# A new static order, 14 warming matmuls and all softmax quarters on GpSimd in a four-layer graph kernel

## The chip, the cores and the metric

The kernel runs on the 8 cores of one Trainium2 chip (trn2), cores 0 to 3 on one die and 4 to 7 on the other. Every core runs the same program on its own 16 of the 128 graphs; there is no traffic between cores. The metric is the device time in microseconds of the slowest core. Lower is better.

## The reference

128 graphs of 128 nodes with 256 features pass through four residual layers; the weights are the same for all graphs:

```python
h = relu(layernorm(x)); x = x + L0(h, adj)      # diffusion over three hops
h = relu(layernorm(x)); x = x + L1(h, adj)      # graph attention
h = relu(layernorm(x)); x = x + L2(h, adj)      # three GCN layers
h = relu(layernorm(x)); x = x + L3(h, mask, adj, adj)

L0: Xw = h@Wv + bv;  e = leaky_relu(Xw@aw_j + (Xw@aw_i)^T + ab);  T = adj*exp(e), rows normalised
    relu(h@Wk0 + (T h)@Wk1 + (T T h)@Wk2 + biases)
L1: Wh = h@W;  softmax over rows of where(adj > 0.5, leaky_relu(Wh1 + Wh2^T), -9e15);  elu(att @ Wh)
L2: relu(adj (h@W1) + b1);  relu(adj (.@W2) + b2);  adj (.@W3) + b3
L3: 8 heads of 64: softmax(q k^T * 64**-0.5, masked)*0.33 + 0.33*adj + 0.33*exp(-adj), times v, @W_out + b_out
```

## The kernel before

**The work.** A core takes its 16 graphs as 8 pairs, n = 1 to 8. A pair passes through the four layers in some hundred small steps, and each step is a helper function with the pair as argument. Weights are split into a high and a low part of type float32r, and a product is the sum of three matmuls: high by high, high by low, low by high. ACT makes the high part (`high_part`), DVE the low one (`low_part`).

**The order.** Each engine has its own list of calls, written out by hand: one for the DMA queue of SP, one for GpSimd (POOL), ACT (scalar), DVE (vector) and PE (tensor). An engine goes through its list in order and stops at a call until the semaphores that the call waits for have come. `upto(name, n)` is the semaphore count that says that step `name` of pair n is done; `again(engine, name, n, k)` waits until the step of pair n - k is done, so that a buffer can be used again; `free(after)` does the same for a PSUM bank, and the names in a PE call, `f_hop0(1, sup2=1)`, are the steps that must have read the bank before. The table BANK gives each product of each pair one of the 8 PSUM banks.

**The steps that the text speaks of.** `load_x`, `load_weight` and others (L266 to L299) issue the loads on SP. `f_stats0` and `f_apply0` (L958, L971) normalise x on DVE, with the power of the variance made on GpSimd by `power` (L365). `f_transpose0` (L1574) transposes the normalised pair on PE, `f_h0` splits it. `biases`, `attention_constant`, `attention0` and `attention1` are one-time products of PE: the sums of bias rows, a constant, and two attention columns that are added to weights k2 (l0_wk[2]) and w1 (l1_w). `keep_clock(count)` issues matmuls of 512 columns on a zero tile `warm` whose result nobody reads. The hop product `f_hop2_hi` and `f_hop2_lo` of pair n multiplies the pair by k2, and `f_sup2` copies the result, `sup`, out. From it come the logits (`f_logits0`, L1670), on DVE the transition matrix (`f_transition`, tile `edge`, L1030 to L1039), its transposes (`f_trans_T`, L1692), and the two sums `f_agg1` and `f_agg0`, which are added to the products `f_hop1` and `f_hop0`. `f_hops` and `f_x1` finish the first layer. In the second, `f_wh_logits` (tile wh_logits, L1076), `f_logits1` (L1731), `f_maxima1` and `f_att1` (tile `edge`, L1093) lead to `f_attend1`. `y_lo` (L1122) makes the low parts of the third layer's results.

In the last layer the scores of a pair fall into four quarters q (two graphs by two sets of four heads). DVE makes the masked maxima (`s_max`, L1158), ACT the exponentials and their sums (`s_exps`, L679), DVE the reciprocals (`s_rsum`, L1164). The exponentials, 128x512 in area_a, are then multiplied by the reciprocals: for quarters 0 and 2 on GpSimd (`probs`, L407), for quarters 1 and 3 on DVE (`s_probs`, L1168). PE transposes the quarter (`s_transpose_p`, L1863), DVE adds the bias `bias_T` (`s_at`, L1175), and `s_attend` and `s_project` end the pair. The helper of PE's matmuls is `mm` (L1560), so most of PE's rows have that line.

```python
            def probs(q, n):
                gp.wait_ge(*upto(f"inv_exps{q}", n))
                gp.tensor_tensor(half(exps, q), half(exps, q), half(inv_exps, q).unsqueeze(2).broadcast_to([P, HALF, N]), ALU.mult)\
                    .then_inc(sem[f"attn{q}"], 1)
```

Of the kernel before, what the change touches and what calls it, by code (L numbers as in the profile page):

```python
# [4 lines left out]
def build(nc, x, adj, adj_t, nodemask, att_cols, l0_wv_t, l0_wk, l0_bk, l1_w, l1_w_t,  # L5
# [28 lines left out]
    WARM_UP = 4  # L34
# [3 lines left out]
    with ctx:  # L38
# [96 lines left out]
        def as_chunks(area, start, width):  # L135
# [14 lines left out]
            "bias": ((0, 1),),  # L150
            "att0": (2,),
            "T_h0": (7, 0, 7, 6, 2, 4, 0, 5),
            "attc": (1,),
# [5 lines left out]
            "TRANS_T": (7, 0, 7, 7, 3, 5, 5, 6),  # L159
# [3 lines left out]
            "H_PRIME": (6, 3, 6, 1, 0, 4, 2, 7),  # L163
            "ZT": (2, 0, 7, 6, 5, 6, 4, 1),
            "Y1": (6, 0, 0, 1, 3, 1, 2, 1),
            "SUP_A": (2, 6, 1, 1, 6, 5, 6, 0),
            "Y2": (4, 2, 6, 3, 7, 0, 6, 6),
            "SUP_B": (6, 4, 3, 3, 2, 5, 3, 2),
            "OUT": (2, 4, 6, 3, 5, 3, 7, 5),
# [91 lines left out]
        def _(sp):  # L261
# [49 lines left out]
            load_weight("k2")  # L311
            load_w1_t()
            load_weight("w1")
            load_weight("k0")
            load_x(2)
            load_adj(1)
            load_adj_t(1)
            load_weight("g1")
            load_x(3)
            load_adj(2)  # L320
            load_weight("g2")
            load_weight("wq")
# [34 lines left out]
        def _(gp):  # L357
# [113 lines left out]
            x3_bias(4)
            x2_bias(6)
            power(3, 5)
            probs(0, 4)
            probs(2, 4)
            power(1, 8)
            distance(6)
            masks(6)
            power(2, 7)
            x2_bias(7)  # L480
            bias(6)
            x3_bias(5)
            probs(2, 5)
            probs(0, 5)
            power(3, 6)
            x2_bias(8)
            power(2, 8)
            masks(7)
            distance(7)
            bias(7)  # L490
            probs(0, 6)
            probs(2, 6)
            x3_bias(6)
            masks(8)
            distance(8)
            power(3, 7)
            x3_bias(7)
            power(3, 8)
            bias(8)
            probs(0, 7)  # L500
            probs(2, 7)
            probs(0, 8)
            probs(2, 8)
            x3_bias(8)

        @block.scalar
        def _(act):
# [189 lines left out]
            f_exp0(1)  # L697
            high_part("g1", D)
            f_trans_T(1)
            f_h0(2)  # L700
            f_agg1(1)
            high_part("g2", D)
# [3 lines left out]
            f_h0(3)  # L706
            high_part("wq", INNER)
# [3 lines left out]
            high_part("g3", D)  # L711
            f_agg1(2)
            f_sup2(3)
            f_row_logit(3)
            high_part("wv", INNER)
            f_exp_adj(1)
            f_exp0(3)
            f_logits1(1)
            f_wh(1)
            f_h0(4)  # L720
            f_exp1(1)
            f_trans_T(3)
# [228 lines left out]
        def _(dve):  # L951
# [182 lines left out]
            def s_stats3(n):  # L1134
                norm_stats(3, x3, n)
# [1134 lines left out]
```

## Time and profile before

| | |
|---|---|
| time, median of 3 runs | 305.43 us (305.1 to 305.77) |
| the profiled execution's own time | 306.96 us |
| its span on the slowest core, core 1 | 305.0 us (cores: 301.3 to 305.0) |
| PE, matmul | 296.2 us, 97% of the span, 2426 instructions |
| PE, weight load | 274.2 us, 90% |
| DVE | 237.9 us, 78% |
| ACT | 193.5 us, 63% |
| POOL (GpSimd) | 88.2 us, 29% |
| DMA | 11.49 MB; the 16 engines mostly idle after the first 15% of the span |

Busy times of engines overlap; a share is one of the core's span. "Idle before" in a row is the time that the engine stood still just before the group, and the name behind it is what ended it. PEld is PE's weight load, which runs beside the matmuls. A matmul's end is modelled, so its start and the next start tell more than its duration. A matmul of plain float32 is two instructions in the trace.

### The profile page before, as it was taken

The numbers are of one execution on the slowest core, as the hardware profiler recorded it, in microseconds if no ns is written. First come the engines' busy times: TensorE is split into PE (matmuls) and PEld (weight loads), VectorE is DVE, ScalarE is ACT, GpSimd is POOL, SyncE is SP. The second block draws the span as 40 slices with busy tenths as digits, with TensorE's granted clock in tenths as the row PEclk, the third lists the DMA queues.
The fourth block names the chain that finished last, engine by engine and source line by source line (L and its number), as shares of the span: only waits on it lengthen the run. The fifth ranks groups of instructions, "written<-read, shape, count | busy, mean of one in ns | idle before, by whom it ended". The sixth has DMA issues, their size and how long they took to land.

```text
span 305.0 us, 7287 instructions; the slowest of 8 cores (301.3 to 305.0 us)
## 1 busy us (share of the span) xinstructions
PE 296.2 (97%) x2426; PEld 274.2 (90%) x2426; DVE 237.9 (78%) x889; ACT 193.5 (63%) x630; POOL 88.2 (29%) x114
## 2 busy tenths in 40 slices
PE   8898989999999999999999999999999999999995
PEld 3696979898999999999999999999999999999895
DVE  1549999999997797799889745787897878547984
ACT  2235777477885697568368676584685796428671
POOL 1101112214363181023603420244350535122021
PEclk9999999999999999999999999999999999999999
DMA  4970652101120000010001000100010001010002
GB/s 91 273 239 3 184 91 55 52 3 40 31 53 3 2 18 2 0 56 0 19 0 38 1 2 0 46 9 2 3 35 2 2 0 35 2 38 0 2 0 73
DMA packets 14895, 11.49 MB, mean 38 GB/s; under 512 B 2949, under 2 KB 13962, under 8 KB 14858
## 3 DMA queue, kind: packets, MB, share of 16 engines
q1 hardware_dynamic: 14858, 11.03, 13.2%
q8 instruction: 20, 0.33, 0.5%
q14 instruction: 17, 0.14, 0.2%
HBM read 8.93 MB, written 2.10 MB: 36 GB/s over the span
## 4 chain that ended last, share of the span: by engine, by line
PE 87%; DMA 5%; DVE 4%; ACT 1%; issue 1%; SPq 1%; POOL 0%; DVEq 0%; ACTq 0%
PE ps L1560 78%; PE ps L1863 5%; PE ps L1574 3%; DMA area_a<-l_wqkv 2%; DMA x<-x 2%; DVE stats L958 1%; DVE hn L971 1%; PE ps L1731 1%; PE ps L1670 0%; PE ps L1692 0%; ACT ps L550 0%; DVE h_lo L982 0%; POOL rstd L365 0%; ACT wv_hi L509 0%; DVE edge L1030 0%
## 5 line engine op out<-in xcount | busy, mean ns | idle before, releaser
L679 ACT ACTIVATE area_a<-ps,row_max 128x128 f32<-128x128 f32 x128 | 45.6, 393 | 14.7 <-DVE row_max L1158 14.6
L365 POOL TENSOR_TENSOR rstd<-veps,expo 128x2 f32<-128x2 f32 x32 | 24.4, 765 | 81.6 <-DVE veps L966 81.4
L1158 DVE CUSTOM_DVE_ANT_0 ps<-penalty,ps 128x128 f32<-128x128 f32 x128 | 32.7, 324 | 3.9 <-PE ps L1560 3.8
L679 ACT ACTIVATION_READ_ACCUMULATOR area_a<-ps,row_max 128x1 f32 x128 | 29.7, 232 | 0.0
L407 POOL TENSOR_TENSOR area_a<-area_a,inv_exps 128x512 f32<-128x512 f32 x16 | 17.4, 1090 | 40.2 <-DVE inv_exps L1164 39.9
L1560 PE MATMUL ps<-k_lo,h_hi 128*128 128x256 f32 (+1 forms) x96 | 27.9, 300 | 0.0
L1560 PE MATMUL ps<-k_hi,h_hi 128*128 128x256 f32 (+1 forms) x96 | 27.2, 292 | 0.0
L403 POOL TENSOR_TENSOR x_biased<-x,bias_rows 128x512 f32<-128x512 f32 x8 | 10.5, 1318 | 55.8 <-DVE x L1189 55.5
L958 DVE BATCH_NORM_STATS2 stats<-x 128x6 f32<-128x256 f32 x64 | 23.9, 414 | 2.8 <-DMA x<-x 2.6
L1560 PE MATMUL ps<-k_hi,h_lo 128*128 128x256 f32 (+1 forms) x96 | 25.2, 307 | 0.0
L1175 DVE TENSOR_TENSOR area_b<-ps,bias_T 128x512 f32<-128x512 f32 x32 | 21.2, 685 | 3.7 <-PE ps L1863 3.6
L982 DVE SCALAR_TENSOR_TENSOR h_lo<-ps,h_hi 128x512 fp32r<-128x512 f32 x24 | 16.5, 687 | 7.3 <-ACT h_hi L651 5.0
L1560 PEld LDWEIGHTS ps<-k_lo,h_hi 128*128 128x128 f32 x96 | 19.3, 201 | 0.2
L1122 DVE TENSOR_TENSOR y_lo<-y,y_hi 128x256 fp32r<-128x256 f32 x32 | 15.9, 534 | 4.5 <-ACT y L630 4.4
L971 DVE TENSOR_SCALAR hn<-x,mv,rstd 128x256 f32<-128x256 f32 x48 | 18.2, 426 | 1.3 <-POOL rstd L365 0.9
L1560 PEld LDWEIGHTS ps<-k_hi,h_hi 128*128 128x128 f32 x96 | 19.2, 200 | 0.1
L1863 PE MATMUL ps<-ident,area_a 128*128 128x128 f32 x128 | 18.2, 274 | 0.0
L1158 DVE DVE_READ_ACCUMULATOR2_ANT row_max<- 128x1 f32 x128 | 18.1, 141 | 0.0
L1560 PEld LDWEIGHTS ps<-k_hi,h_lo 128*128 128x128 f32 x96 | 17.6, 202 | 0.4 <-DVE zt_lo L1115 0.2
L1560 PE MATMUL ps<-g_lo,y_hi 128*128 128x256 f32 x64 | 16.7, 293 | 0.0
L1560 PE MATMUL ps<-area_c 64*128 64x128 f32 x256 | 16.4, 278 | 0.1
L1560 PE MATMUL ps<-wout_lo,ot_hi 128*128 128x256 f32 x64 | 16.5, 292 | 0.0
(168 smaller groups left out, 945.6 us busy)
## 6 DMA issues: line engine op xcount, KB each, us to landing
x<-x SPq DMA_DIRECT2D x8, 256.0 KB, 5.3
out_x<-x SPq DMA_DIRECT2D x8, 256.0 KB, 2.2
area_a<-l_wqkv SPq DMA_DIRECT2D x3, 512.0 KB, 8.8
adj_ij<-adj SPq DMA_DIRECT2D x8, 128.0 KB, 4.3
adj_ji<-adj_t SPq DMA_DIRECT2D x8, 128.0 KB, 3.0
area_b<-l_wk SPq DMA_DIRECT2D x3, 256.0 KB, 7.5
area_c<-l_w SPq DMA_DIRECT2D x2, 256.0 KB, 7.1
area_c<-l_wout SPq DMA_DIRECT2D x1, 512.0 KB, 7.2
```

The costliest lines, as they stand in the source:

```text
L365: gp.tensor_tensor(rstd[k][n % 2][:, :], veps[k][n % 2][:, :], expo[:, :], ALU.pow).then_inc(sem[f"rstd{k}"], 1)
L403: gp.tensor_tensor(x3_biased[:, :, :], x3[:, :, :], per_graph(bout_bc), ALU.add).then_inc(sem["x3_biased"], 1)
L407: gp.tensor_tensor(half(exps, q), half(exps, q), half(inv_exps, q).unsqueeze(2).broadcast_to([P, HALF, N]), ALU.mult)\
L679: e = act.activation(half(exps, q)[:, i, :], bank(f"dots{q}", n)[:, i * N:(i + 1) * N], ACT.Exp, bias=half(row_max, q)[:, i:i + 1], scale= ...
L958: b = dve.bn_stats(stats[k][s][:, g, :], src[:, g, :])
L971: dve.tensor_scalar(hn[k][:, g, :], src[:, g, :], mv[k][n % 2][:, g, 0:1], rstd[k][n % 2][:, g:g + 1], ALU.subtract, ALU.mult).then_inc(se ...
L982: dve.scalar_tensor_tensor(low[:, :, :, :].rearrange("p c g n -> p (c g n)"), full, 0.0, high[:, :, :, :].bitcast(fp32).rearrange("p c g n ...
L1122: dve.tensor_tensor(ys[layer][1][:, c, :], y_raw[layer][:, c, :], ys[layer][0][:, c, :].bitcast(fp32), ALU.subtract).then_inc(sem[f"y{laye ...
L1158: last = dve.tensor_tensor_reduce(out=scores, in0=penalty[n % 2][:, q // 2, :], in1=scores, scale=1.0, scalar=CAP, op0=ALU.add, op1=ALU.mi ...
L1175: dve.tensor_tensor(half(attn_T, q), bank(f"PROBS_T{q}", n).rearrange("p (h n) -> p h n", n=N), bias_T[n % 2][:, q // 2, :].unsqueeze(1).b ...
L1560: return pe.matmul(o, lhsT, rhs, start=start, stop=stop, skip_group_check=True)
L1863: last = pe.transpose(bank(f"PROBS_T{q}", n)[:, i * N:(i + 1) * N], half(exps, q)[:, i, :], ident[:, :])
```

## The change

The program computes the same thing. All five lists of calls are reordered, and with them the BANK table; four things stand out.

- *The loads.* x(1) and the columns now come first, then the bias rows, x(2), the transposed Wv and the weights k2, k0, k1. Adjacency, masks and the weights of later layers are reordered too.
- *The head of PE's list.* 14 warming matmuls instead of 4 at the start, then the transposes of pair 1 at once; biases, constant and attention0 follow, 3 warming matmuls, and the hop. attention1 moves behind the first transition, which also loses its 4 warming matmuls.
- *The fill.* The hop of pair 3 moves ahead of the second product of pair 2, the transposes of pairs 2 and 3 move up, and the steps of later pairs come earlier against those of earlier ones.
- *The probabilities.* All four quarters of every pair are multiplied on GpSimd; the 16 calls of `s_probs` leave DVE's list. `masks` of GpSimd gets one more wait, for bias_T of two pairs earlier.

```diff
-    WARM_UP = 4
+    WARM_UP = 14
...
-            "T_h0": (7, 0, 7, 6, 2, 4, 0, 5),
+            "T_h0": (0, 3, 1, 0, 1, 3, 6, 5),
...
+            load_x(1)
+            load_columns()
             load_bias_rows()
-            load_columns()
-            load_weight("k1")
-            load_x(1)
+            load_x(2)
             load_wv_t()
             load_weight("k2")
-            load_w1_t()
-            load_weight("w1")
             load_weight("k0")
-            load_x(2)
+            load_weight("k1")
             load_adj(1)
...
                 for q in range(4):
                     again(gp, f"row_max{q}", n, 2)
+                again(gp, "bias_T", n, 2)
...
             bias(8)
             probs(0, 7)
             probs(2, 7)
+            probs(3, 7)
+            probs(1, 7)
             probs(0, 8)
             probs(2, 8)
+            probs(1, 8)
+            probs(3, 8)
             x3_bias(8)
...
             s_rsum(1, 7)
-            s_probs(1, 7)
-            s_rsum(3, 7)
-            s_probs(3, 7)
...
             pe.wait_ge(sem["const_set"], 1)
             keep_clock(WARM_UP)
             pe.wait_ge(sem["const_set"], 3)
+            f_transpose0(1)
             biases()
-            keep_clock(8)
+            attention_constant()
             attention0()
-            f_transpose0(1)
-            attention_constant(bias_rows=1)
-            attention1()
-            f_hop2_hi(1, att0=1)
+            keep_clock(3)
+            f_hop2_hi(1, bias_rows=1)
             f_hop2_lo(1)
-            f_hop1(1)
-            f_logits0(1, att1_cols=1)
-            f_hop0(1, sup2=1)
-            keep_clock(4)
-            f_trans_T(1, h0_lo=1)
-            f_transpose0(2, bias_rows=1)
-            f_agg1(1)
-            f_hop2_hi(2, sup2=1)
-            f_agg0(1)
+            f_transpose0(2, bias_rows=1)
+            keep_clock(1)
+            f_logits0(1, c0=1)
+            f_hop1(1, sup2=1)
+            f_hop0(1)
+            f_trans_T(1, sup2=1)
+            attention1(att0=1)
+            f_transpose0(3, trans_T=1)
+            f_hop2_hi(2, h0_lo=1)
+            f_agg1(1)
             f_hop2_lo(2)
-            f_logits0(2, h0_lo=2)
+            f_agg0(1)
+            f_logits0(2, h0_lo=3)
```

**PE, from the start of its list to the first hop matmul.** The rows are PE's instructions; warm is the warming tile, bk_rows and x4 hold bias rows, cols and x3 (the transposed Wv) the attention products, x3_biased the transposed W of the second layer, hn0 the normalised pair, k2_lo by h0_hi the hop. Before:

```order
L1560 MATMUL ps<-warm 128x512 x4
L1560 MATMUL ps<-bk_rows,ones 128x256
L1560 MATMUL ps<-x4,ones 128x256 x2
L1560 MATMUL ps<-warm 128x512 x8
L1560 MATMUL ps<-cols,x3 128x2 x4
L1574 MATMUL ps<-ident,hn0 128x128 x4
L1560 MATMUL ps<-cols 128x2 x2
L1560 MATMUL ps<-cols,x3_biased 128x2 x4
L1560 MATMUL ps<-k2_lo,h0_hi_1 128x258
```

Now:

```order
L1561 MATMUL ps<-warm 128x512 x14
L1575 MATMUL ps<-ident,hn0 128x128 x4
L1561 MATMUL ps<-bk_rows,ones 128x256
L1561 MATMUL ps<-x4,ones 128x256 x2
L1561 MATMUL ps<-cols 128x2 x2
L1561 MATMUL ps<-cols,x3 128x2 x4
L1561 MATMUL ps<-warm 128x512 x3
L1561 MATMUL ps<-k2_lo,h0_hi_1 128x258
```

The transposes of hn0 stand directly behind 14 warming matmuls and no longer behind biases and attention0; the product of cols and x3_biased is gone from this place.

**PE, from the end of pair 1's products to the hop of pair 2.** edge0 is the transition that DVE makes; its transposes wait for DVE. Before:

```order
L1560 MATMUL ps<-k0_lo,h0_hi_1 128x256
L1560 MATMUL ps<-k0_hi,h0_hi_1 128x256
L1560 MATMUL ps<-warm 128x512 x4
L1692 MATMUL ps<-ident,edge0 128x128 x2
L1574 MATMUL ps<-ident,hn0 128x128 x4
L1560 MATMUL ps<-sup2,trans_T 128x256 x2
L1560 MATMUL ps<-k2_lo,h0_hi_0 128x258
```

Now:

```order
L1561 MATMUL ps<-k0_lo,h0_hi_1 128x256
L1561 MATMUL ps<-k0_hi,h0_hi_1 128x256
L1693 MATMUL ps<-ident,edge0 128x128 x2
L1561 MATMUL ps<-cols,x3_biased 128x2 x4
L1575 MATMUL ps<-ident,hn0 128x128 x4
L1561 MATMUL ps<-k2_lo,h0_hi_0 128x258
```

The four warming matmuls ahead of the transition are gone, the attention product of cols and x3_biased stands behind it, and the sum over sup2 and trans_T has left the place ahead of the hop.

**GpSimd, in the middle of its list (pairs 5 to 7).** area_a<-area_a,inv_exps is one quarter of probabilities; rstd is a power, both_in, penalty, exp_adj and bias_T belong to masks and bias, x2_biased and x3_biased are added bias rows. Before:

```order
L407 TENSOR_TENSOR area_a<-area_a,inv_exps 128x512 x2
L365 TENSOR_TENSOR rstd3_0<-veps3_0,expo 128x2
L397 TENSOR_TENSOR x2_biased_0<-x2,bias_rows 128x512
L365 TENSOR_TENSOR rstd2_0<-veps2_0,expo 128x2
L381 TENSOR_SCALAR both_in_1<-mask_u8,mask_col 128x128 x2
L384 TENSOR_SCALAR penalty_1<-both_in_1 128x256
L369 TENSOR_TENSOR exp_adj<-adj_ji_1,exp_adj 128x256
L391 TENSOR_TENSOR bias_T_1<-exp_adj,both_in_1 128x256
L407 TENSOR_TENSOR area_a<-area_a,inv_exps 128x512 x2
L403 TENSOR_TENSOR x3_biased<-x3,bias_rows 128x512
L381 TENSOR_SCALAR both_in_0<-mask_u8,mask_col 128x128 x2
L384 TENSOR_SCALAR penalty_0<-both_in_0 128x256
```

Now:

```order
L369 TENSOR_TENSOR exp_adj<-adj_ji_0,exp_adj 128x256
L408 TENSOR_TENSOR area_a<-area_a,inv_exps 128x512 x2
L382 TENSOR_SCALAR both_in_0<-mask_u8,mask_col 128x128 x2
L385 TENSOR_SCALAR penalty_0<-both_in_0 128x256
L392 TENSOR_TENSOR bias_T_0<-exp_adj,both_in_0 128x256
L408 TENSOR_TENSOR area_a<-area_a,inv_exps 128x512 x2
L398 TENSOR_TENSOR x2_biased_0<-x2,bias_rows 128x512
L408 TENSOR_TENSOR area_a<-area_a,inv_exps 128x512
L382 TENSOR_SCALAR both_in_1<-mask_u8,mask_col 128x128 x2
L385 TENSOR_SCALAR penalty_1<-both_in_1 128x256
L408 TENSOR_TENSOR area_a<-area_a,inv_exps 128x512 x3
L404 TENSOR_TENSOR x3_biased<-x3,bias_rows 128x512
```

A pair has four quarters here instead of two, and they stand between the other rows, so a quarter waits in order for masks, biases and other quarters.

## Rows read from the trace of the kernel before

**Rows 1.** Windows of core 0: us, then each engine's busy time (instructions).

```profile
24.40:60.00 35.60, 32.92 (x240) 30.25 (x238) 34.25 (x113) 23.40 (x57) 8.74 (x10) 1.00 0.33 82
60.00:290.00 230.00, 229.78 (x1999) 217.66 (x1998) 184.82 (x720) 156.94 (x538) 73.79 (x92) 1.00 0.05 15
```

**Rows 2.** PE's waits on core 0: total us, times, longest.

```profile
PE ps L1670 <- ACT sup L509: 0.9, 1, 0.9
PE ps L1731 <- DVE wh_logits L1076: 0.8, 1, 0.8
PE ps L1560 <- DVE edge L1093: 0.7, 1, 0.7
```

**Rows 3.** The list of cores.

```profile
core 0: 303.6 us, clock 1.000
core 1: 305.0 us, clock 0.998
core 2: 301.3 us, clock 0.994
```

**Rows 4.** Timeline of PE, core 0, 1 to 25 us: start, duration, what.

```profile
1.30 1.89 PE L1560 MATMUL ps<-warm 128*128 128x512 bf16 x4 [1.30 <-POOL warm L410]
3.12 1.22 PE L1560 MATMUL ps<-bk_rows,ones 3*128 3x256 f32 x2
...
5.98 3.59 PE L1560 MATMUL ps<-warm 128*128 128x512 bf16 x8
9.72 1.87 PE L1560 MATMUL ps<-cols,x 128*128 128x2 f32 x8
11.82 1.12 PE L1574 MATMUL ps<-ident,hn 128*128 128x128 f32 x4 [0.23 <-DVE hn L971]
12.73 0.85 PE L1560 MATMUL ps<-cols 128*128 128x2 f32 x4
13.44 1.85 PE L1560 MATMUL ps<-cols,x_biased 128*128 128x2 f32 x8
15.15 0.56 PE L1560 MATMUL ps<-k_lo,h_hi 128*128 128x258 f32 x1
...
19.55 0.38 PE L1670 MATMUL ps<-ident,sup 128*128 128x128 f32 x2
...
23.52 1.13 PE L1560 MATMUL ps<-sup,trans_T 128*128 128x256 f32 x4
24.40 0.37 PE L1560 MATMUL ps<-k_lo,h_hi 128*128 128x258 f32 x1
```

**Rows 5.** Core 2: windows (the number behind POOL's is the granted clock), PE's timeline.

```profile
8.60:12.00 3.40, 2.96 (x25) 2.59 (x23) 2.39 (x7) 1.50 (x4) 1.07 (x1) 1.00 1.02 275
12.00:15.40 3.40, 3.40 (x18) 3.40 (x18) 3.05 (x11) 1.12 (x3) 0.00 (x0) 0.51 0.94 213
...
16.62 0.28 PE L1560 MATMUL ps<-k_hi,h_hi 128*128 128x256 f32 x1
16.74 0.38 PE L1670 MATMUL ps<-ident,sup 128*128 128x128 f32 x2
```

**Rows 6.** Timeline of core 0, the queue, ACT and DVE, 2 to 12 us.

```profile
2.13 0.43 SPq L266 DMA_DIRECT2D area_b<-l_wk  x1
...
6.90 0.63 ACT L509 ACTIVATE k_hi<-area_b 128x512 fp32r<-128x512 f32 x1 [4.90 <-DMA area_b<-l_wk]
...
8.91 0.75 DVE L958 BATCH_NORM_STATS2 stats<-x 128x6 f32<-128x256 f32 x2 [1.80 <-DMA x<-x]
...
11.35 0.73 DVE L971 TENSOR_SCALAR hn<-x,mv,rstd 128x256 f32<-128x256 f32 x2 [0.60 <-POOL rstd L365]
```

**Rows 7.** Groups of lines, core 1: busy us, mean ns; L1122: min/median/max ns.

```profile
L407 POOL TENSOR_TENSOR area_a<-area_a,inv_exps 128x512 f32<-128x512 f32 x16 | 17.4, 1090 | 40.2 <-DVE inv_exps L1164 39.9
L1168 DVE TENSOR_TENSOR area_a<-area_a,inv_exps 128x512 f32<-128x512 f32 x16 | 10.9, 683 | 0.2
...
L1122 DVE TENSOR_TENSOR y_lo<-y,y_hi x32: 395/420/1509, 62.6 to 262.3; 128x256 fp32r<-128x256 f32 x32
```

More of the change, by code:

```diff
@@ L483, in _ @@
             probs(2, 5)
[L484 to L485 removed]
             x2_bias(8)
[L487 removed]
+            probs(0, 6)
             masks(7)
+            probs(3, 6)
+            probs(2, 6)
+            probs(1, 6)
+            x3_bias(6)
             distance(7)
[L490 to L495, printed above, removed]
             power(3, 7)
             x3_bias(7)
+            masks(8)
@@ L1278, in _ @@
+            y_lo(2, 1)
+            f_wh_logits(3)
+            f_zt_lo(2)
+            f_stats0(8)
+            f_stats1(5)
+            f_maxima1(3)
+            s_x3(1)
+            y_lo(1, 2)
+            f_att1(3)
+            f_h1_lo(4)
+            s_stats3(1)
+            f_apply1(5)
+            f_apply0(7)
+            f_pos(3)
+            f_wh_logits(4)
+            f_x2(3)
+            f_h1_lo(5)
             s_apply3(1)
+            f_stats2(3)
+            f_apply0(8)
             f_cap(4)
-            f_x2(3)
+            norm_shift(2, 3)
@@ L1337, in _ @@
+            y_lo(2, 3)
+            f_h1_lo(6)
+            f_pos(5)
+            s_rsum(3, 1)
+            f_wh_logits(6)
+            f_x2(5)
+            f_stats2(5)
+            s_at(1, 1)
+            norm_shift(2, 5)
+            f_cap(6)
+            s_at(3, 1)
+            f_maxima1(6)
+            s_at(2, 1)
+            f_zt_lo(5)
+            f_att1(6)
+            f_hops(7)
+            f_x1(7)
+            f_stats1(7)
+            f_transition(8)
             s_ot_lo(0, 1)
             s_ot_lo(1, 1)
+            y_lo(2, 4)
@@ new lines, in _ @@
+            s_max(3, 3)
+            s_at(0, 3)
+            s_rsum(3, 3)
+            s_rsum(1, 3)
+            y_lo(1, 5)
+            s_x3(4)
+            s_stats3(4)
+            s_rsum(2, 3)
+            f_h1_lo(8)
+            f_pos(7)
+            f_wh_logits(8)
+            y_lo(1, 6)
+            s_at(1, 3)
+            s_apply3(4)
+            s_at(3, 3)
+            y_lo(2, 5)
+            s_h3_lo(4)
+            f_x2(7)
+            f_stats2(7)
+            s_at(2, 3)
+            norm_shift(2, 7)
@@ new lines, in _ @@
+            f_hop0(5, wh=2, wh_logits=2)
+            f_aggregate(1, agg1=4)
+            f_attend1(2, wh=2, wh_logits=2)
+            f_transpose0(6, x1=4)
+            f_trans_T(5, h0_lo=5)
+            f_first_hi(1, trans=5)
+            f_first_lo(1)
+            f_hop2_hi(6, trans_T=5, sup2=5)
+            f_agg1(5)
+            f_hop2_lo(6)
+            s_support_a_hi(1, zt_lo=1)
+            s_support_a_lo(1)
+            f_logits0(6, x2=2)
+            f_transpose1(3, sup2=6)
+            f_agg0(5)
@@ new lines, in _ @@
+            f_hop1(6, y1=1)
+            f_wh_hi(3, sup2=6, sup_a=1)
+            s_second(1, agg1=5)
+            f_aggregate(2, h1_lo=3)
+            f_wh_lo(3)
+            s_support_b_hi(1, x1=5)
+            f_first_hi(2, h0_lo=6)
+            s_support_b_lo(1)
+            f_logits1(3, trans=6)
+            f_first_lo(2)
+            f_trans_T(6, y2=1)
+            f_transpose1(4, zt_lo=2)
+            s_third(1, wh=3, wh_logits=3)
+            s_support_a_hi(2, sup_b=1)
+            f_agg1(6)
@@ new lines, in _ @@
+            f_hop0(6, y1=2)
+            s_support_a_lo(2)
+            f_attend1(3, h1_lo=4)
+            f_wh_hi(4, trans_T=6, wh=3, wh_logits=3)
+            f_wh_lo(4)
+            f_transpose1(5, agg1=6)
+            s_second(2, sup_a=2)
+            f_transpose0(7, x3=1)
+            f_wh_hi(5, x2=3, wh=4, wh_logits=4)
+            s_transpose3(1, h1_lo=5)
+            f_logits1(4, masked1=3)
+            f_wh_lo(5)
+            f_agg0(6)
+            s_support_b_hi(2, wh=4, wh_logits=4)
@@ new lines, in _ @@
+            s_transpose_p(3, 1, wh=6, wh_logits=6)
+            f_hop0(7, attn_T1=1)
+            f_aggregate(5, q=2)
+            s_transpose_p(2, 1, x2=5)
+            f_hop2_hi(8, attn_T3=1, masked1=6)
+            f_hop2_lo(8)
+            f_agg0(7)
+            s_support_a_lo(4)
+            f_logits0(8, sup2=8)
+            s_attend(0, 1, zt_lo=5, attn_T2=1)
+            s_attend(1, 1)
+            s_second(4, agg1=7)
+            s_project_hi(0, 1, sup2=8)
+            s_project_hi(1, 1, sup_a=4)
@@ new lines, in _ @@
+            f_wh_lo(7)
+            s_transpose3(3, attn_T0=2)
+            s_transpose_p(1, 2, agg1=8)
+            f_agg0(8)
+            s_transpose_p(2, 2, x2=6)
+            s_values(0, 2, attn_T1=2, exps3=2)
+            s_values(1, 2)
+            s_transpose_p(3, 2, wh=7, wh_logits=7)
+            f_first_hi(5, attn_T2=2)
+            f_logits1(7, wh=7, wh_logits=7)
+            s_attend(0, 2, v=2)
+            s_attend(1, 2)
+            s_keys(3, h3_lo=3, x1=8)
+            s_queries_hi(3, attn_T3=2, masked1=7)
```

1373 lines of the change are left out of this document (627 added, 746 removed), and 49 rows, old and new, of the table BANK.

## The prediction

> **What bounds the kernel now.** I read in this order. The windows of core 0 [rows 1] give the shape: from 60 to 290 us the matmul engine PE is busy 229.78 of 230 us, so nothing but PE's own work sets the pace there, and an edit of DVE, ACT or GpSimd can win nothing in it. The loss lies ahead: PE is busy 32.92 of the 35.6 us from 24.4 to 60, while DVE is busy 34.25 of them, so DVE paces this filling of the pipeline. The waits of PE [rows 2] name the holes: 0.9 us for sup, 0.8 for wh_logits, 0.7 for edge (L1093), each once.
>
> The core list [rows 3] and the PE rows of the head [rows 4, 5] say what the head is worth. The first logit transpose (L1670) starts at 19.55 us on core 0 and at 16.74 on core 2, and their spans are 303.6 and 301.3: from this transpose to the end it is 284.05 and 284.56 us. A us won ahead of it is nearly a us of the end, whatever lies behind.
>
> Why is the head long? Its matmuls run at TensorE's lower clock: 8 warming matmuls of 512 columns took 3.59 us and 4 took 1.89, so one more costs 0.43 us, which is 1.2 GHz [rows 4]. The clock column gives no level before the first change that it records, so on core 0 I go by these rows. A 258-column matmul then takes 0.43 x 258/512 = 0.215 us; at the full clock they are 0.12 apart, 16.62 to 16.74 [rows 5]. The hop of pair 1 starts at 15.15 and that of pair 2 at 24.40, 9.25 us later [rows 4].
>
> **Which time the sum is made against.** The profiled execution took 306.96 us, 1.96 more than core 1's span of 305.0 [rows 3]. This core 1 is 1.4 us behind core 0. The median of the timed runs, 305.43, is 1.53 below the profiled time and fits a slowest core like core 0: 303.6 + 1.96 = 305.56. So I work on core 0 and take the gain from 305.43; from the profiled 306.96 the same gain would leave 305.0.
>
> **The change, part by part.**
> (1) *The load order.* x(1) is issued first instead of sixth. On core 0 the first 256 KB load, k1, was issued at 2.13 and released ACT at 6.90, 4.8 us; x(1) released DVE at 8.91 [rows 6]. Issued where the first load stood, at about 0.7, x(1) lands between 5.0 (k1's time less a little, as k1 had company from its start) and 7.5 (8.91 less the 1.4 us that the queue starts sooner). I take 5.0, as nothing large is ahead of it or beside it. From x landed to the start of the first normalised half it was 11.35 - 8.91 = 2.44 us [rows 6], and half a us more until the half is done and seen: PE can transpose at 7.9. Fourteen warming matmuls from 1.30 take at most 14 x 0.43 = 6.0 us, to 7.3: they delay nothing.
>
> (2) *The head on PE.* Behind these transposes PE now has, before the hop: the biases, the constant, attention0 and 3 warming matmuls; attention1 moves behind the transition. By the starts in rows 4, at the low clock: transposes 12.73 - 11.82 = 0.9, biases 5.98 - 3.12 = 2.9, constant 13.44 - 12.73 = 0.7, attention0 at most 1.9, 3 warm 1.3. Sum 7.6 us, hop 1 at 15.5. At the full clock half of it, 3.8, which gives 11.7; but DVE's order (bias copies, constant, low part of k2) then comes last, three operations of up to 0.7 us and their waits, so 12.5. I take 14.7, near the low-clock end: the warming may lift the clock for a while, and a part of the biases runs faster. It was 15.15: gain 0.45 (bounds -0.35 and 2.65).
>
> (3) *From hop 1 to hop 2.* Before: 9.25 us. Now the hop's 12 matmuls, 2.6; until sup is copied 1.3 more, covered by the transposes of pair 2 and one warming matmul; the logits 0.35; 24 matmuls of the two other products at 0.12, 2.9; transition transposes 0.3; attention1 at the full clock 0.95; transposes of pair 3 0.45. Sum 8.85, and 0.15 as the clock rises later against the hop: 9.0, gain 0.25. In exchange agg1(1), 24.40 - 23.52 = 0.88, is still owed, and 0.45 of pair 3 is done: -0.43. The four warming matmuls and the hole that stood ahead of the transition pay for attention1.
>
> (4) *The holes of the fill.* PE idles 35.6 - 32.92 = 2.68 us from 24.4 to 60 [rows 1], 2.4 of them in the three waits of rows 2. Ahead of the logits of pair 2 now stands agg0(1), 0.88; ahead of the logits of pair 1's second layer a transition and a whole product; ahead of the edge two products and more. All three are covered. But DVE is 96% busy and does the same work: what PE no longer waits for there it may wait for at the transition of pair 3. I take 1.7 as gone (bounds 0 and 2.68). Late next is DVE's work between the transitions of pairs 1 and 3.
>
> (5) *The probabilities.* 16 pieces leave DVE, 16 x 0.683 = 10.9 us, and go to GpSimd, 16 x 1.09 = 17.4 us [rows 7]. GpSimd, busy 73.79 of the 230 us [rows 1], has room; a piece takes 0.4 us longer to reach its transpose. PE's queue hides that, as it hides the pieces that are on GpSimd now (0.22 us idle in 230): cost 0, and 16 x 0.4 = 6.5 us if the cover is gone. At the very end the last quarter pays 0.4 but no longer queues behind DVE's other work: 0 taken, bounds -0.5 and 0.5. The new wait for bias_T in masks is for work two pairs old: 0. One thing speaks against the move: y_lo takes 420 ns mostly and 1509 at most, 1.09 more, as much as a GpSimd piece [rows 7]. If each added piece held DVE so, 16 x 1.09 = 17.4 us, DVE would have 6.5 us more than before instead of 10.9 less, still within its room of 45 us in the middle: 0 for the sum. The Trainium skill, SBUF — State Buffer, "Who interferes with whom", states that a DVE instruction with two SBUF inputs and a GpSimd instruction that reads SBUF exclude each other for a whole instruction; the maximum of 1509 ns agrees, and by the rule alone this part of the change brings DVE nothing.
>
> (6) Other bank numbers, the order of the rest, 2 more warming matmuls (16 to 18): 0, hidden by PE's full queue from 60 us on. Uncovered, one hole of a reordering costs like those of rows 2, 0.7 to 0.9.
>
> Sum of gains: 0.45 + 0.25 - 0.43 + 1.7 = 2.0 us, so **303.4 us**.
>
> **The rivals.**
> B, *the clock holds.* With 14 matmuls and the transposes at once behind, the full clock may last until hop 1. Then it starts at 12.5 instead of 14.7, and its 12 matmuls take 0.12 instead of 0.215, 1.1 less: 303.4 - 2.2 - 1.1 = 300.1. Against it: core 2 had a granted clock of 1.00 from 8.6 to 12.0 and 0.51 from 12.0 to 15.4, with PE shown busy 2.96 of 3.40 us ahead of the fall [rows 5], with the attention products and transposes of the list. The new head holds the same small work, and the slowest of eight cores counts. The Trainium skill, TensorE: Matmul & The Clock Gate, "Why this matters for your kernels", holds that sustained matmuls reach the full clock and that it stays without long gaps. By that rule the time is B's; core 2's rows disagree with it.
>
> C, *DVE's pace alone.* The holes move instead of going; items 2 and 3 leave 0.3: 305.1. For it: DVE's 96%; against: three named waits with work to put there.
>
> D, *slower: GpSimd's queue.* The place is the transposes of quarters 1 and 3 (L1863). Their pieces now stand in GpSimd's order behind another piece, 1.04 + 0.4 = 1.4 us late. If one in five of these delays shows, 16 x 1.4 / 5 = 4.5 us, the time is 307.9. It decides from 2.0 us, an eighth of a us for each piece. Against: the 0.22 us of rows 1.
>
> That the change doesn't do what it says, x(1) early and the hop not, is half of my forecast.
>
> **How the numbers follow.** Forecast 0.50 (302.2 to 304.8), B 0.19 (300.0 to 302.2), C 0.18 (304.8 to 305.6), D 0.13. This kernel's measurement tells some 0.2%, 0.6 us, from no change: faster is below 304.8, slower above 306.0. Faster 0.50 + 0.19 + 0.07 of C = 0.76; same 0.11 of C and 0.01 of D; slower 0.12. The range 300.2 to 305.4 leaves out D and the edges of B and C.
>
> **What would show it.** Right: the first transposes of hn at about 7.9; the hop at 14 to 15.5 on the slow cores with matmuls 0.21 apart; no PE waits for sup and wh_logits; PE still full from 60 to 290; GpSimd some 17 us busier. B: the hop at 12.5, matmuls 0.12 apart. C: new PE waits of over 1.5 us between 30 and 50. D: L1863 waiting for GpSimd. The forecast is wrong if the gain comes behind 60 us, from PE's middle or the tail.

## The result and the profile after

| | before | changed |
|---|---|---|
| time, median | 305.36 us (4 runs) | 311.60 us (4 runs, 311.25 to 312.92) |
| ratio | 1 | 1.0211 [1.0179, 1.0243] |
| the profiled execution's time and slowest span | 306.96, 305.0 us | 311.69, 309.6 us |

In some executions the cores of one die run slower at a lower granted clock; the ratios, here and below, are of the others alone.

The changed kernel is 2.1% slower, where 303.4 us was forecast. Its line numbers are the old ones plus 1 (PE, POOL) or 17 (DVE, ACT): L1093 of before, the edge of the second layer, is L1110 now, and L958 is L975.

The list of cores comes first, beside [rows 3]:

```profile
core 0: 303.5 us, clock 0.993
core 1: 305.0 us, clock 0.989
core 2: 309.3 us, clock 0.983
core 3: 309.6 us, clock 0.977
```

The cores lie 6 us apart; before, those of [rows 3] lay 3.7 apart. Cores 0 and 1 have the spans that they had; cores 2 and 3 set the time of this execution. In the second of the four executions all eight cores lie between 306.9 and 309.0 us, so the loss isn't tied to two cores. Windows tell where it arises. Core 0, and then core 2 (columns as in [rows 1], the granted clock is the number behind POOL's):

```profile
24.40:60.00 35.60, 31.77 (x220) 28.98 (x219) 29.95 (x108) 20.19 (x55) 7.58 (x7) 0.95 0.26 64
60.00:290.00 230.00, 228.15 (x1976) 214.88 (x1975) 176.68 (x696) 154.18 (x529) 90.33 (x107) 1.00 0.05 15
```

```profile
24.40:60.00 35.60, 28.52 (x192) 25.78 (x191) 26.31 (x92) 18.00 (x47) 6.34 (x6) 0.90 0.35 64
46.50:50.00 3.50, 0.00 (x0) 0.00 (x0) 2.37 (x9) 0.00 (x0) 1.06 (x1) 0.74 0.16 55
50.00:53.30 3.30, 2.57 (x8) 2.24 (x9) 3.16 (x15) 0.49 (x1) 0.00 (x0) 0.50 0.00 0
60.00:290.00 230.00, 228.12 (x1957) 215.31 (x1957) 177.02 (x683) 154.56 (x521) 90.48 (x108) 1.00 0.05 15
```

Ahead, [rows 1] had 32.92 us of PE in 24.4 to 60; now it is 31.77 on core 0 and 28.52 on core 2, which also has a stretch at 1.2 GHz, granted 0.50 from 50.0 to 53.3 us, behind 3.5 us in which PE did nothing. Behind 60 us, PE has 228.15 us of 230 instead of 229.78: 1.6 us of small gaps that were not there. Of PE's waits on core 2 these name both (total us, times, longest):

```profile
PE ps L1561 <- DVE edge L1110: 6.3, 1, 6.3
PE ps L1561 <- ACT h_hi L668: 0.9, 1, 0.9
PE ps L1575 <- ACT trans_T L526: 0.5, 1, 0.5
PE ps L1561 <- ACT zt_hi L526: 0.4, 1, 0.4
```

One wait is as large as the loss: 6.3 us, once, for the edge of pair 1. It is 6.1 us on core 3, 3.0 on core 0 and 2.6 to 3.8 on the rest. The waits for h_hi and zt_hi are most of what is new behind 60 us, the one for trans_T lies in the fill. No row of GpSimd stands among the waits, apart from the memset ahead of the first matmul. PE's timeline of core 2 around the hole:

```profile
44.16 0.28 PE L1561 MATMUL ps<-k_hi,h_hi 128*128 128x256 f32 x1
50.73 2.05 PE L1561 MATMUL ps<-wh,edge 128*128 128x256 f32 x4 [6.29 <-DVE edge L1110]
```

And DVE's, in the same stretch:

```profile
40.12 0.42 DVE L1103 TENSOR_REDUCE neg_max<-edge 128x2 f32<-128x256 f32 x1
47.56 0.75 DVE L975 BATCH_NORM_STATS2 stats<-x 128x6 f32<-128x256 f32 x2 [7.02 <-DMA x<-x]
...
48.71 0.68 DVE L1027 TENSOR_TENSOR g_lo<-area_c,g_hi 128x512 fp32r<-128x512 f32 x1
49.31 0.69 DVE L1064 TENSOR_TENSOR ps<-ps,bias_rows 128x512 f32<-128x512 f32 x1
49.91 0.15 DVE L1107 RECIPROCAL inv_sum<-sum 128x2 f32<-128x2 f32 x1
50.10 0.48 DVE L1110 TENSOR_SCALAR edge<-edge,inv_sum 128x128 f32<-128x128 f32 x2
```

DVE finished neg_max of pair 1 at 40.5 and then stood still for 7.02 us until x(5) had landed. Behind the statistics of x(5) stand a low part of weight g2, f_hops(3), and only then f_att1(1), the edge that PE stopped for at 44.4. None of these needs x(5); they stand behind it in the list. And why did x(5) come so late? SP's queue on core 2:

```profile
27.96 7.75 SPq L288 DMA_DIRECT2D adj_ij<-adj  x2
35.75 0.47 SPq L298 DMA_DIRECT2D mask_u<-nodemask  x1
36.26 0.43 SPq L299 DMA_DIRECT2D mask_col_u<-nodemask  x1
36.74 6.39 SPq L284 DMA_DIRECT2D x<-x  x1
```

The second adj_ij, of pair 5, was held until DVE had read the adjacency of pair 3 for its transition, which ends at 35.3. Then came the two mask loads, and x(5) behind them: its issue took 6.39 us (0.37 is usual for the same line), and it landed at 47.5, 10.8 us after 36.74. The DMA view of core 2 from 30 to 56 us (packets; then queue issues, KB, median us from issue to landing):

```profile
DMA packets 3684, 1.50 MB, mean 58 GB/s; under 512 B 2162, under 2 KB 3381, under 8 KB 3682
x<-x SPq DMA_DIRECT2D x2, 256.0 KB, 7.1
mask_u<-nodemask SPq DMA_DIRECT2D x1, 256.0 KB, 7.0
mask_col_u<-nodemask SPq DMA_DIRECT2D x1, 2.0 KB, 10.6
```

In the kernel before, the order on SP was the same (an adjacency, the masks, x(5)), and x(5) was issued at 38.7 us on core 0, which took 2.5 us. But there f_stats0(5) stood fourteen calls behind f_att1(1) in DVE's list, where it now stands three ahead of it, and DVE came to it only at 53.7.

The head, in contrast, did better than forecast. Core 2, DVE and PE, beside [rows 4]:

```profile
5.77 0.73 DVE L988 TENSOR_SCALAR hn<-x,mv,rstd 128x256 f32<-128x256 f32 x2 [0.83 <-POOL rstd L365]
```

```profile
1.30 6.09 PE L1561 MATMUL ps<-warm 128*128 128x512 bf16 x14 [1.30 <-POOL warm L411]
7.23 0.60 PE L1575 MATMUL ps<-ident,hn 128*128 128x128 f32 x4
...
10.61 1.44 PE L1561 MATMUL ps<-warm 128*128 128x512 bf16 x3
11.63 0.64 PE L1561 MATMUL ps<-k_lo,h_hi 128*128 128x258 f32 x1
...
18.38 0.41 PE L1693 MATMUL ps<-ident,edge 128*128 128x128 f32 x2
...
19.83 0.37 PE L1561 MATMUL ps<-k_lo,h_hi 128*128 128x258 f32 x1
```

The first transposes start at 7.23 (6.37 on core 0), the hop at 11.63 (10.77), the first transition (L1693) at 18.38 (16.39); before, L1692 stood at 22.64 on core 0 and 19.83 on core 2. The hop of pair 2 starts at 19.83, and at 17.84 on core 0, where it was 24.40 [rows 4]. GpSimd has all 32 quarters (core 1, beside [rows 7]):

```profile
L408 POOL TENSOR_TENSOR area_a<-area_a,inv_exps 128x512 f32<-128x512 f32 x32 | 33.3, 1051 | 64.1 <-DVE inv_exps L1181 64.0
```

### The profile page after: what moved, and what is told of

Read it like the earlier page. It is cut to its first block, busy times and chain, and to the rows that moved or that the text cites. A ratio compares the mean times of both kernels' runs of the same rounds, so it can differ in the third digit from the quotient of the medians.

```text
span 309.3 us, 7284 instructions; the slowest of 8 cores (303.5 to 309.6 us)
## 1 busy us (share of the span) xinstructions
PE 295.0 (95%) x2427; PEld 272.2 (88%) x2428; DVE 230.9 (75%) x873; ACT 193.1 (62%) x630; POOL 105.7 (34%) x130
## 4 chain that ended last, share of the span: by engine, by line
PE 72%; DVE 18%; DMA 3%; issue 3%; ACT 1%; POOL 1%; SPq 0%; DVEq 0%; ACTq 0%; POOLq 0%
PE ps L1561 65%; PE ps L1864 4%; DMA x<-x 3%; DVE stats L975 3%; PE ps L1575 2%; DVE y_lo L1139 2%; DVE hn L988 1%; DVE h_lo L999 1%; DVE mv L980 1%; DVE ps L1064 1%; DVE x L1069 1%; DVE x L1123 1%; DVE veps L983 1%; DVE zt_lo L1132 1%; DVE edge L1047 1%
## 5 line engine op out<-in xcount | busy, mean ns | idle before, releaser
L365 POOL TENSOR_TENSOR rstd<-veps,expo 128x2 f32<-128x2 f32 x32 | 25.1, 786 | 95.0 <-DVE veps L983 94.6
L408 POOL TENSOR_TENSOR area_a<-area_a,inv_exps 128x512 f32<-128x512 f32 x32 | 33.3, 1050 | 63.9 <-DVE inv_exps L1181 63.7
L975 DVE BATCH_NORM_STATS2 stats<-x 128x6 f32<-128x256 f32 x64 | 23.9, 414 | 11.1 <-DMA x<-x 10.9
L988 DVE TENSOR_SCALAR hn<-x,mv,rstd 128x256 f32<-128x256 f32 x48 | 19.3, 446 | 2.7 <-POOL rstd L365 2.6
L641 ACT ACTIVATE y_hi<-ps,cols 128x256 fp32r<-128x256 f32 x32 | 13.6, 483 | 6.3 <-PE ps L1561 6.3
L1561 PE MATMUL ps<-h_hi,wq_lo 128*128 128x256 f32 x64 | 15.9, 287 | 1.0 <-ACT h_hi L668 0.9
L1561 PEld LDWEIGHTS ps<-area_c 64*128 64x128 f32 x256 | 15.0, 188 | 2.1 <-issue 1.8
```

The costliest lines, as they stand in the source:

```text
L365: gp.tensor_tensor(rstd[k][n % 2][:, :], veps[k][n % 2][:, :], expo[:, :], ALU.pow).then_inc(sem[f"rstd{k}"], 1)
L641: act.activation(ys[layer][0][:, c, :], bank(f"Y{layer}", n)[:, c * G * N:(c + 1) * G * N], ACT.Relu, bias=(gb1 if layer == 1 else gb2)[:, ...
L975: b = dve.bn_stats(stats[k][s][:, g, :], src[:, g, :])
L988: dve.tensor_scalar(hn[k][:, g, :], src[:, g, :], mv[k][n % 2][:, g, 0:1], rstd[k][n % 2][:, g:g + 1], ALU.subtract, ALU.mult).then_inc(se ...
L1561: return pe.matmul(o, lhsT, rhs, start=start, stop=stop, skip_group_check=True)
```

## The experiments

The main theory, called M in the expectations, is this: x(5) lands late because it is queued behind the masks; DVE waits for it in order, and the edge of pair 1, which PE needs, stands behind that wait; the fall of the clock adds to the hole. The rivals are S (SP's wait for pair 3 is what makes x(5) late), O (only DVE's order is at fault), and G or D (GpSimd's queue or the middle of the kernel).

**1. The masks behind x(5).**

```diff
             load_adj(5)
-            load_masks()
             load_x(5)
+            load_masks()
```

> Edit: the two mask loads of SP's list go behind load_x(5); nothing else. In the changed kernel DVE waits 7.0 us for x(5) on core 2, and edge of pair 1, two steps behind in DVE's list, keeps PE waiting 6.3 us. Theory M (x(5) is late because it stands behind the masks' small packets): x(5) is issued right behind adj_ij(5), at about 35.8, lands before DVE comes to it at 40.5; DVE's wait and PE's wait for edge (L1110) fall below 1 us on every core; the clock does not fall at 46; core 2 gets 6.3 us and 1.3 us of half clock back, so the time is about 303.8 (302.5 to 305). Rival S (x(5) is late because load_adj(5) holds SP until the transposes of pair 3, at 35.3, whatever follows): the wait shrinks by the 1 us that the masks' issues take, time 310 to 311. Rival G (the loss is GpSimd's queue or the bank order in the middle): the time stays at 310 to 312 even if the wait goes.

Measured: 304.77 us, ratio to before 0.998 [0.9952, 1.0009]. The queue and DVE, core 0 of this run, which is its slowest:

```profile
35.93 0.37 SPq L284 DMA_DIRECT2D x<-x  x1
36.34 2.50 SPq L298 DMA_DIRECT2D mask_u<-nodemask  x1
```

```profile
40.91 0.75 DVE L975 BATCH_NORM_STATS2 stats<-x 128x6 f32<-128x256 f32 x2 [0.38 <-DMA x<-x]
```

x(5) is issued at 35.9 in 0.37 us and is there at 40.9; DVE waits 0.38 us here and at most 0.63 on the other cores, instead of 3.4 to 7.0. PE waits for L1110 on no core, and PE's 24.4 to 60 us window on core 0 shows 34.43 us. Moving one call gives back 6.8 us of 311.6. M holds, S and G fall. The time lies in the prediction's range, which proves none of its terms; see below.

**2. The other side: DVE's wait put later, the loads left.**

```diff
             f_maxima1(1)
-            f_stats0(5)
             low_part("g2", D)
...
             f_transition(4)
+            f_stats0(5)
             f_apply0(5)
```

> Edit: f_stats0(5) of DVE's list goes behind f_transition(4), so that f_hops(3), f_att1(1), f_h1_lo(2) and the transition of pair 4 no longer stand behind it; the loads stay as they are. Theory M: x(5) still lands at about 47.5 on core 2, so the wait for edge (L1110) goes, but PE stops 2.3 us of work later at the transposes of hn of pair 5 (L1575), for 3 to 4.5 us on cores 2 and 3; time 307 to 310. Rival O (only the order of DVE's list was at fault, the load has enough time): no PE wait over 1 us is left between 40 and 60 us, time 302.5 to 305. Rival G (GpSimd, middle): 310 to 312.

Measured: 308.87 us, 1.0105 [1.0077, 1.0133]. Core 6, PE's waits:

```profile
PE ps L1575 <- DVE hn L988: 3.2, 1, 3.2
```

The wait for the edge is gone. On cores 0 to 3 PE waits only 0.5 us for the normalised pair 5, on cores 4 to 7 it waits 2.3 to 3.7 us, and the spans go from 300.0 to 306.1. So the order alone brings some 2.7 us of the 6.8, and the rest needs the load: these are M's numbers, and O falls.

**3. The probabilities back on DVE.**

```diff
             s_rsum(1, n)
+            s_probs(1, n)
```

and the same for quarter 3, all pairs; the 16 calls `probs(1, n)`, `probs(3, n)` leave GpSimd.

> Edit: the probabilities of quarters 1 and 3 go back to DVE, each piece directly behind its reciprocal (16 pieces), and leave GpSimd's list; loads and the rest stay. Theory M: the hole at 44 us is untouched (edge wait 6 us on cores 2 and 3), PE was busy 149.5 of 150 us from 100 to 250, so the time stays within 1 us of 311.6. Rival D of the prediction (GpSimd's queue costs PE): the time falls by 3 to 6 us, to 306 to 309. If DVE's room is short: up to 2 us slower.

Measured: 313.17 us, 1.0251 [1.0221, 1.0281], with PE's wait for the edge at 6.0 us on core 0. Its median is 1.6 us above the changed kernel's, though the two intervals overlap. D had forecast 3 to 6 us less, so GpSimd's queue costs PE nothing that shows. Nor does the move leave DVE where it was: DVE is busy 240.7 us of this kernel's span and 230.9 of the changed one's, 9.8 us less for 16 pieces that take 11.7 us here.

**4. The hole filled.**

```diff
             f_hop0(4, masked1=1)
+            free({"x1": 2})
+            for _ in range(24):
+                mm(bank("H_PRIME", 1), warm[:, 0:P], warm[:, :])
             f_attend1(1, x1=2)
```

> Edit: 24 warming matmuls of 512 columns (0.22 us each at the full clock, 5.2 us in all) stand ahead of f_attend1(1), in the bank that it writes, so PE works through most of its wait; their result is overwritten. It tells the wait from the clock. Theory M with a clock term: on cores 2 and 3 the clock no longer falls behind 46 us, edge comes at the same time, and what follows it runs at the full clock: 1.3 us less on core 2, 3.2 on core 3 (half of the time at the lower clock behind 50.7); time 308.5 to 310.5. Rival (the clock costs nothing of its own, or falls anyway): 311.3 or more.

Measured: 310.53 us, 1.0151 [1.0125, 1.0177]. Core 2:

```profile
43.92 5.35 PE L1561 MATMUL ps<-warm 128*128 128x512 bf16 x24
50.45 1.10 PE L1561 MATMUL ps<-wh,edge 128*128 128x256 f32 x4 [1.18 <-DVE edge L1110]
```

The edge comes at 50.4 as before, and the clock is granted in full from 44 to 60 us. The product over wh and edge takes 1.10 us instead of 2.05. The medians differ by 1.1 us: that is the clock's share in the time, at the low end of what was expected. The rest of the loss is the wait itself.

**5. Only the smaller mask load late.** mask_u (256 KB) stays ahead of x(5), mask_col_u (2 KB, one byte at a time) goes behind it; `load_masks` is split into two helpers for it.

```diff
-            load_masks()
+            load_mask_rows()
             load_x(5)
+            load_mask_columns()
```

> Edit: of the two mask loads only the second, mask_col_u (2 KB, transposed, one byte at a time), goes behind load_x(5); mask_u (256 KB, broadcast) stays ahead of it. Theory C (the one-byte packets of mask_col_u hold x(5) back): x(5) lands by 42, no PE wait for edge over 1 us, time 304 to 306. Theory R (mask_u holds it): DVE still waits 3 us or more for x(5), time 308 to 311. If both have a share: 306 to 308.

Measured: 308.11 us, or 307.9 over the executions that the ratio uses, 1.0065 [1.0031, 1.0098]. Core 1, its slowest, queue and DVE:

```profile
35.71 0.47 SPq L298 DMA_DIRECT2D mask_u<-nodemask  x1
36.22 0.43 SPq L284 DMA_DIRECT2D x<-x  x1
```

```profile
44.81 0.75 DVE L978 BATCH_NORM_STATS2 stats<-x 128x6 f32<-128x256 f32 x2 [4.31 <-DMA x<-x]
```

x(5) is issued in 0.43 us, yet it is there only at 44.8, 8.6 us later; PE waits 3.6 us for the edge and 0.9 to 2.9 on the other cores. Moving the small load gives back 3.5 to 3.7 of the 6.8 us, the waits of 6 us among them, and mask_u holds the other half. Theory C, which gave all to the one-byte packets, falls; both loads have a share.

**6. The price of the probabilities without the hole**: edits 1 and 3 together.

> Edit: masks behind load_x(5), as in e1, and the probabilities of quarters 1 and 3 back on DVE, as in e3. It prices the move to GpSimd without the hole. The prediction's term of 0: the time is e1's 304.8 within 0.6. Theory V (the pieces on DVE come behind its other work, as e3's 313.2 against 311.6 and its longer waits for area_b suggest): 305.8 to 306.6. Rival D (GpSimd's queue costs PE): 300 to 303.

Measured: 306.10 us, 1.0013 [0.999, 1.0036]; experiment 1 had 0.998 [0.9952, 1.0009]. The intervals overlap, but with experiment 3 it is the second pair of kernels with the same sign: 1.3 and 1.6 us for the move to GpSimd. In the profiled executions PE is busy 217.3 to 217.4 of the 220 us from 60 to 280 on every core, against 218.1 or 218.2 in experiment 1; this 0.8 us is the pieces' own. The remainder need not be: on core 4, the slowest, a piece of the hole is back (PE waits 1.9 us for the edge), although x(5) stands ahead of the masks.

```profile
43.14 0.75 DVE L959 BATCH_NORM_STATS2 stats<-x 128x6 f32<-128x256 f32 x2 [2.58 <-DMA x<-x]
```

The pieces stand here right behind their reciprocals, which is not where the kernel before had all of them, so this is the price in the new order.

**7. Four warming matmuls instead of 14**, on top of edit 1.

```diff
-    WARM_UP = 14
+    WARM_UP = 4
```

> Edit: masks behind load_x(5), and 4 warming matmuls at the start of PE's list instead of 14; the transposes of pair 1 still come first. Theory W (the 14 are what lets the clock rise ahead of the biases and the hop, and x(1) sets the transposes at 7.2 us either way): the first transposes stay at 7.2, what follows runs 0.21 us a matmul to some 12 us and more, hop 1 starts 1 to 2.5 us later, time 306 to 307.5. Rival (the gain of the head is the early x(1) alone): within 0.6 of e1's 304.8.

Measured: 306.93 us, 1.0045 [1.0025, 1.0065], 2.2 us more than experiment 1. The head of core 7, first here, then in experiment 1:

```profile
1.30 1.89 PE L1561 MATMUL ps<-warm 128*128 128x512 bf16 x4 [1.30 <-POOL warm L411]
6.58 1.09 PE L1575 MATMUL ps<-ident,hn 128*128 128x128 f32 x4 [3.39 <-DVE hn L988]
...
13.91 0.78 PE L1561 MATMUL ps<-k_lo,h_hi 128*128 128x258 f32 x1
```

```profile
11.42 0.36 PE L1561 MATMUL ps<-k_lo,h_hi 128*128 128x258 f32 x1 [0.48 <-DVE k_lo L1005]
```

PE stands still for 3.39 us where the other ten stood, the same transposes take 1.09 us instead of 0.60, and the hop starts 2.5 us later. Behind the 14 the level is 2.4 GHz by the spacing of the rows; behind the 4 it is 1.2 up to the hop, on every core. The warming is not free everywhere. Behind the 4, PE starts the transposes 0.56 us after DVE begins hn (6.24 against 5.68 on core 0). Behind the 14 it starts them 1.46 us after it on core 2 of the changed kernel (7.23 against 5.77), since the warming took 6.09 us there: some 0.9 us of delay, against 0.2 on core 0, where it took 5.23.

**8, 9. The kernel before, with one edit each.** First DVE's order:

```diff
+            f_stats0(5)
             f_att1(1)
...
             f_apply1(3)
-            f_stats0(5)
```

> The kernel before with one edit: f_stats0(5) of DVE's list goes directly ahead of f_att1(1), as it stands ahead of it in the changed kernel. If the loss is a load that lands late behind the masks and a DVE that waits in order for it (theory M), the kernel before must get the same hole: x(5) was issued there at 37.8 to 40.1 and lands some 8 to 10 us later, DVE comes to it at 42; PE waits for edge (L1093 of before) 3 to 6 us instead of 0.7, and the time rises by 3 to 6 us, to 308.5 to 311.5. Rival (the hole needs the new order of the whole): 305 to 306.5.

Measured: 310.48 us, 1.0159 [1.0114, 1.0203]. Core 1, its slowest, PE's waits and DVE:

```profile
PE ps L1560 <- DVE edge L1093: 6.1, 1, 6.1
```

```profile
46.72 0.75 DVE L958 BATCH_NORM_STATS2 stats<-x 128x6 f32<-128x256 f32 x2 [4.70 <-DMA x<-x]
```

The hole is implanted: 5.1 us for one moved call, in a kernel that has none of the change's other parts. On cores 3 and 7 DVE doesn't wait for x(5), and PE's wait for the edge is 1.3 us there; the 0.6 us above the 0.7 of the kernel before is then probably the work of f_stats0(5) itself. Then the loads, as in edit 1:

> The kernel before with one edit: the two mask loads go behind load_x(5), as in e1. Theory M: its DVE came to x(5) only at 53 us, so the late landing was covered and the edit changes nothing: within 0.6 us of 305.4. Rival (late loads cost the kernel before as well): 303 to 304.7.

Measured: 305.77 us, 1.001 [0.9997, 1.0023]: nothing, as its DVE came to x(5) late enough. The late load costs nothing alone (experiment 9), and the early wait with an early load costs little (experiment 1, in the changed kernel; in the kernel before it was not run). Together they cost 5.1 us there and 6.8 us in the changed kernel.

**10, 11. The masks behind x(6).** In one kernel with a swap that was to cover the 0.9 us wait for h_hi of pair 8, in the other without it.

```diff
             load_x(6)
+            load_masks()
...
-            s_values(1, 7)
             s_transpose3(8, x4_1=5)
+            s_values(1, 7)
             s_queries_hi(8, exps0=7, q=7)
```

> Edit: both mask loads behind load_x(6), so that x(6) doesn't share the queue with them either, and in PE's list s_values(1, 7) goes behind s_transpose3(8), to cover the 0.9 us in which PE waits for h_hi of pair 8 at 272 us (L668). Theory: the hole at 44 us stays away, the wait for h_hi goes, time 303.9 (303.2 to 304.5), below both kernels. Rival (the 0.9 us comes back at the end, since ACT and DVE of pair 8 set it): e1's 304.8.

> Edit: the changed kernel with both mask loads behind load_x(6), without the swap in PE's list. f4, with the swap, took 303.7, and its PE still waited 1.0 us for h_hi of pair 8, since ACT made the exponentials of pair 7 ahead of it: the swap moved 1.6 us of work ahead of the wait and the wait stayed. If the swap gave nothing, this kernel takes f4's 303.7 within 0.5; if the gain of f4 over e1 (304.8) was the swap's, it takes 304.5 to 305.

Measured: 303.66 us, 0.9947 [0.9927, 0.9966], with the swap; 303.83 us, 0.9955 [0.9938, 0.9971], without. Both beat both kernels. They are also 1 us below experiment 1, for putting the masks behind x(6) as well; which wait that removes stays open. The swap gave nothing, the wait is as long as it was (core 2 of the kernel with it):

```profile
PE ps L1561 <- ACT h_hi L668: 1.0, 1, 1.0
```

ACT's list has the exponentials of pair 7's first quarter ahead of this h_hi; moving PE's transposes ahead does not let ACT make it sooner. How to win back the 1.6 us of new waits behind 60 us thus stays open.

## Why the prediction was wrong

**The step that failed is (4), and in it the sentence on what is late next.** It gave the holes of the fill a gain of 1.7 us with bounds 0 and 2.68, so nothing below zero, and named DVE's work between the transitions of pairs 1 and 3. The loss is DVE's wait, not its work: f_stats0(5) had moved ahead of f_att1(1), and no row was read for when x(5) lands. Item (1) followed x(1) alone through the queue; the same queue, read for each load that DVE now asks for earlier, had the answer: x(5) issued at 40.10 on core 1 of the kernel before, with the masks ahead of it, while the new list wants it at 40. On cores 2 and 3 the wait was 6.3 and 6.1 us where a gain of 1.7 had been put. Experiments 1, 8 and 9 show the cause, 2 its two halves.

**(1), the load of x(1).** Right in kind, the gain too small: x(1) landed at 3.7 instead of 5.0 and the transposes start at 7.23 instead of 7.9. That the 14 matmuls "delay nothing" is wrong on core 2: they end last there, by some 0.9 us (experiment 7).

**(2), hop 1.** 14.7 forecast with bounds from 12.5; 11.63 on core 2, 10.77 on core 0, outside the bounds. (Its five terms add up to 7.7 us, not 7.6.) The low-clock end was taken, but the clock was up when the biases ran (1.02 us for the x,ones products, against 1.9 in experiment 7). Rival B's mechanism, given 0.19, is what happened on cores 0, 4 and 6 as far as the hole, and on core 3 up to the hop. On cores 1, 2, 5 and 7 the clock fell ahead of the hop, whose matmuls are 0.21 us apart there. Experiment 7 prices the ten extra warming matmuls at 2.2 us. The Trainium skill, TensorE: Matmul & The Clock Gate, "Why this matters for your kernels", was weighed there as the rule that sustained matmuls bring and hold the full clock: the head of core 0 agrees, with the hop at 10.77 and full clock; core 2 does not, as its granted clock was 0.50 from 10.6 to 14.0 us without a gap in PE's rows.

**(3), hop to hop.** 9.0 forecast, 8.2 on core 2 (19.83 - 11.63), 7.1 on core 0. The clock makes the difference between the two: the hop's matmuls take 1.5 us on core 0 and 2.6 on core 2, as forecast. The 0.8 us on core 2 is spread over small terms, the largest being sup and its logits, 1.2 us instead of 1.65.

**(5), the probabilities.** 0 forecast with half a us either way; the medians of experiments 3 and 6 say 1.6 and 1.3 us gained, of which 0.8 us shows on every core behind 60 us (experiment 6). Item (5) had costed DVE's relief at nothing because PE was full; PE was not full in the new order. GpSimd's piece took 1.05 us (1.09 forecast). DVE was busy 230.9 us in the span, from 237.9 in the kernel before, but that difference holds the new order too; the edits that move the pieces alone show 9.8 us (experiment 3, 240.7 against 230.9) and 9.7 (experiment 6, 240.7 against 231.0). y_lo still has a maximum of 1520 ns [rows 7]. The Trainium skill, SBUF — State Buffer, "Who interferes with whom", states that a DVE instruction with two SBUF inputs and a GpSimd instruction that reads SBUF contend. That maximum agrees; but the 16 pieces took 11.7 us on DVE in experiment 3, so at most some 2 us of their time came back as such blocking, and the prediction's reading, that by the rule alone DVE gains nothing, doesn't hold here.

**(6), the rest of the order.** 0 forecast. PE is busy 228.15 instead of 229.78 us behind 60: 1.6 us lost in waits for h_hi, zt_hi, sup and area_b. Without the hole the gains of the head and the fill, less this, leave the 0.8 us of experiment 1, not 2.0, and its interval still holds no change at all. That its 304.8 lies near 303.4 is partly luck, errors that cancel: the head was sized too small, and the middle was taken as better than it was.

**The rivals.** C's sign in the profile, a new PE wait of over 1.5 us between 30 and 50, is what came, though it priced it at no more than the old holes; D came nearest in time (307.9) and has nothing to do with it. No case had a load in it, and the range ended 6 us short.

## What to carry to other kernels

When a static order moves a step ahead, list the external arrivals that it waits for, and for each the row in the queue of the kernel before: issued when, behind what, landed when. Where an in-order engine would stand at a wait, the price is that of whoever needs what is queued behind it, and the cover that it had in the old order is no evidence for the new one. A load goes behind whatever is due sooner; here the masks were needed only at 70 us (GpSimd's mask_col, core 0 of experiment 1).

## What the runs showed of the hardware

x(5), 256 KB, is taken up by DVE 4.8 to 5.2 us after its issue when it stands ahead of the masks (the cores of experiment 1 that waited for it; in experiment 6 it was 5.0 to 7.2), 5.9 to 8.6 us behind mask_u alone (experiment 5), and 7.2 to 10.8 behind both (the changed kernel); mask_col_u holds 2 KB and takes 10.6 us to land on core 2. The Trainium skill, DMA: Bandwidth & Descriptors, "Two DMAs through the same engine are not ordered", states that within one queue of one DMA engine descriptors start in order. The trace agrees as far as it goes: x(5) takes 10.8 us behind the two mask loads and some 5.0 ahead of them. How many of the 2,162 packets of under 512 bytes belong to which mask the trace doesn't split.

The same program has PE wait 2.6 us for the edge on core 1 and 6.3 on core 2. In experiment 3, equal to it up to there, cores 0 and 6 have the long wait (6.0 and 6.4 us), cores 2 and 3 the short one (3.0 and 2.6). Neither the time of x(5)'s issue (34.8 to 37.4 us) nor the core tells which. What decides it stays open.

The clock fell in or behind the hole on six cores. Core 2 shows 0.50 from 50.0 to 53.3 us, core 3 from 47 to 53 and 0.59 from 53 to 57, so it was low for some 3 us longer at nearly the same wait (6.3 and 6.1 us); why is open. Core 0, whose wait was 3.0 us, shows 0.52 from 46.5 to 50.0. Cores 1 and 7, with 2.6 and 2.8 us, show 1.00 throughout. With PE busy in the hole core 2 kept it too (experiment 4).
